# A macaron block (feed-forward, selective scan, feed-forward): which engine sums the state tiles, and how TensorE's banks in PSUM are shared

**Trace summary.** One profiled execution on the slowest core, in us unless ns is written; L12 is line 12 of the kernel. 1 busy time (PEld: TensorE's weight loads), 2 busy tenths in 40 slices (PEclk: granted clock), 3 DMA queues, 4 the chain that ended last, 5 costly groups with the idle time before them and its releaser, 6 DMA issues.

```text
span 892.5 us, 9728 instructions; the slowest of 8 cores (888.2 to 892.5 us)
## 1 busy us (share of the span) xinstructions
PE 705.6 (79%) x2900; PEld 439.9 (49%) x2900; DVE 801.4 (90%) x1051; ACT 491.3 (55%) x1018; POOL 486.4 (54%) x357
## 2 busy tenths in 40 slices
PE   0679998686679678886787797789598969889896
PEld 0356646444246455653355464436355645556664
DVE  6798878899999999998999999998999999999873
ACT  3736565873485455584586449657455445553331
POOL 2624313855367865585558956454985656560311
PEclk9999989798779789997999698898679988999998
DMA  8100010100000100000100110110001100100000
GB/s 260 10 0 2 0 38 0 48 24 25 25 24 12 37 24 24 25 25 24 38 24 12 36 36 25 30 26 24 30 25 41 30 25 30 36 7 7 12 13 19
DMA packets 20389, 25.65 MB, mean 29 GB/s; under 512 B 5536, under 2 KB 11552, under 8 KB 20336
## 3 DMA queue, kind: packets, MB, share of 16 engines
q1 hardware_dynamic: 20336, 25.02, 9.6%
HBM read 22.79 MB, written 2.23 MB: 28 GB/s over the span
## 4 chain that ended last, share of the span: by engine, by line
PE 33%; DVE 32%; issue 17%; ACT 12%; POOL 4%; DMA 1%; DVEq 0%; POOLq 0%; SPq 0%; ACTq 0%
DVE state L1419 11%; PE ps L1259 10%; PE ps L1286 6%; DVE y L1442 6%; PE ps L1195 6%; DVE conv L1365 3%; ACT ps L1018 2%; PE ps L1173 2%; PE ps L1205 2%; PE ps L1232 2%; POOL state L822 1%; ACT summed L915 1%; PE ps L1149 1%; PE ps L1271 1%; ACT kept L1040 1%
## 5 line engine op out<-in xcount | busy, mean ns | idle before, releaser
L822 POOL TENSOR_TENSOR state<-du,b_sb 128x1024 f32<-128x1024 f32 x128 | 306.1, 2413 | 175.4 <-PE ps L1195 163.8
L1419 DVE TENSOR_TENSOR_SCAN state<-ps,state 128x1024 f32<-128x1024 f32 x128 | 291.8, 2280 | 7.8 <-ACT ps L1018 7.4
L1195 PE MATMUL ps<-ident,state 128*128 128x128 f32 x1024 | 185.8, 311 | 99.2 <-DVE y L1442 74.6
L1195 PEld LDWEIGHTS ps<-ident,state 128*128 128x128 f32 x1024 | 132.8, 157 | 208.9 <-DVE y L1442 129.1
L1018 ACT ACTIVATE ps<-delta,a_neg 128x511 f32<-128x511 f32 x256 | 167.0, 682 | 119.4 <-DVE state L1419 117.9
L1259 PE MATMUL ps<-wgu,xqT 128*128 128x352 f32 x512 | 181.2, 482 | 12.3 <-ACT xqT L1055 6.6
L1442 DVE SCALAR_TENSOR_TENSOR y<-ps,csb,y 128x512 f32<-128x512 f32 x192 | 141.5, 737 | 22.8 <-PE ps L1195 22.3
L1259 PEld LDWEIGHTS ps<-wgu,xqT 128*128 128x128 f32 x512 | 93.9, 199 | 65.2 <-issue 27.5
L1286 PE MATMUL ps<-wd,hqT 128*128 128x256 f32 (+1 forms) x384 | 105.8, 412 | 6.9 <-ACT hqT L1093 6.8
L855 POOL TENSOR_TENSOR hq<-hq,h_scale 128x704 f32<-128x704 f32 x32 | 48.3, 1511 | 99.3 <-DVE hq L595 99.3
L1286 PEld LDWEIGHTS ps<-wd,hqT 128*128 128x128 f32 (+1 forms) x384 | 72.2, 201 | 36.3 <-issue 14.0
(11 more groups left out here) (149 smaller groups left out, 1007.7 us busy)
## 6 DMA issues: line engine op xcount, KB each, us to landing
b_sb<-b_rows SPq DMA_DIRECT2D x64, 256.0 KB, 3.1
tokens<-in_L_attn_x SPq DMA_DIRECT2D x4, 512.0 KB, 9.9
out<-tokens SPq DMA_DIRECT2D x16, 128.0 KB, 1.7
win<-in_L_attn_w_in SPq DMA_DIRECT2D x1, 1024.0 KB, 10.7
y<-in_L_ffn_w_down SPq DMA_DIRECT2D x1, 704.0 KB, 8.6
delta<-in_L_ffn_w_gate SPq DMA_DIRECT2D x1, 512.0 KB, 5.4
du<-in_L_ffn_w_up SPq DMA_DIRECT2D x1, 512.0 KB, 8.9
wout<-in_L_attn_w_out SPq DMA_DIRECT2D x1, 512.0 KB, 10.3
```

The costliest lines, as they stand in the source:

```text
L822: ins = G.tensor_tensor(state[:, m % NST, of, :], du[:, u % 2, of, :], b_sb[:, m % NB, :].unsqueeze(1).to_broadcast([P, ND // 2, UT]), ALU ...
L1195: last = T.transpose(bank(TURNED[k % len(TURNED)])[:, d * P:(d + 1) * P], state[:, m % NST, d, k * P:(k + 1) * P], ident[:, :])
L1419: V.tensor_tensor_scan(flat(state[:, m % NST, of, :]), flat(decay[:, at:at + ND // 2, :]), flat(state[:, m % NST, of, :]), 0.0, ALU.mult, ...
```

**Timings so far.**

| | before |
|---|---|
| time, median of 3 executions | 895.08 us |
| time of the profiled execution | 894.26 us |
| its span, slowest core (the cores: 888.2 to 892.5) | 892.5 us |
| DVE busy | 801.4 us (90%) |
| PE busy | 705.6 us (79%) |
| ACT busy | 491.3 us (55%) |
| POOL busy | 486.4 us (54%) |
| mean granted PE clock of that core | 0.898 |

**Computes.**

```python
# x: (16, 1024, 256) float32; D_INNER 512, D_STATE 16, feed-forward width 704
x = x + 0.5 * ffn(layernorm(x))
x = x + mixer(layernorm(x))
x = x + 0.5 * ffn(layernorm(x))

def ffn(x):        # fp4_linear rounds both operands to 8 levels, per block of 16 values
    h = silu(fp4_linear(x, w_gate)) * fp4_linear(x, w_up)
    return fp4_linear(h, w_down)

def mixer(x):      # returns out + residual
    x_ssm, x_gate = split(rmsnorm(x) @ w_in)
    u = silu(causal_conv(x_ssm, 4 taps))
    dt, B, C = split(u @ w_x)
    delta = softplus(dt @ w_dt + 2 * b_dt)
    # for each of 16 states n, over the time t:
    #   h[t] = exp(delta[t] * A[n]) * h[t-1] + delta[t] * u[t] * B[t, n]
    #   y[t] += C[t, n] * h[t]
    return ((y + u * D) * silu(x_gate)) @ w_out + x
```

**Modification.** Tile 2 of each step goes the way of tile 0: an ACT copy scaled by C and a matmul with the identity, into a second bank (banks 4 and 3). Bank 3, which the feed-forward's turning and its down projection used, is thus taken; turning of x and of the first part of h moves into the gate bank, the rest of h and the down projection into the up bank, in a fixed order of waits. The tanh is written into hm2, and its own tile th is gone. The scan is issued per channel block of 512 columns. The schedule's steps follow, and its candidates are ranked by replays in a model with randomly varied durations and delays.

```diff
-KEPT = (0,)
-MIX_BANK, TURNED, DECAY_BANKS = 5, (2,), (6, 7)
+KEPT = (0, 2)
+MIX_BANK, TURNED, DECAY_BANKS, KEPT_BANKS = 5, (2,), (6, 7), (4, 3)
...
-REPLAYS = ((0, 1.0), (1100, 1.15), (2200, 1.3))
+SHORT_LIST, REPLAYS = 12, ((0, 0), (450, 1), (900, 2), (1350, 3), (1800, 4), (2250, 5), (2700, 6), (3150, 7))
...
-    def replay(order, phase, late):
+    def replay(order, phase, seed):
+        rng = np.random.default_rng(seed)
+        off = dict(zip(steps, rng.uniform(0.98, 1.04, len(steps))))
+        late = dict(zip(steps, rng.uniform(0.75, 1.5, len(steps))))
...
-            plans.append((sum(replay(order, *how) for how in REPLAYS), len(plans), order))
+            plans.append((replay(order, *REPLAYS[0]), len(plans), order))
+    plans = [(sum(replay(order, *how) for how in REPLAYS), n, order) for _, n, order in sorted(plans)[:SHORT_LIST]]
...
                     if c >= NDEC:
-                        a.wait_ge(S["scan_done"], (c - NDEC) * 2 // ND + 1)
+                        a.wait_ge(S["scan_done"], c - NDEC + 1)
...
+                        at = KEPT.index(k)
                         if m:
-                            a.wait_ge(S["kept_sum"], m)
-                        A.activation(kept[:, :], bank(TURNED[k % len(TURNED)]), ACT.Copy, scale=csb[:, u % 2, k, NS + n:NS + n + 1])\
+                            a.wait_ge(S["kept_sum"], len(KEPT) * (m - 1) + at + 1)
+                        A.activation(kept[:, at, :], bank(TURNED[k % len(TURNED)]), ACT.Copy, scale=csb[:, u % 2, k, NS + n:NS + n + 1])\
                             .then_inc(S["kept_read"], 1)
...
                 def x_turn(i):
                     a.wait_ge(S["xqT_ps"], i + 1)
-                    A.activation(xqT[:, :, :].rearrange("p c t -> p (c t)"), b3[:, 0:KD * P], ACT.Copy)\
+                    A.activation(xqT[:, :, :].rearrange("p c t -> p (c t)"), gate_bank[:, 0:KD * P], ACT.Copy)\
                         .then_inc(S["xqT_sb"], 1)
...
                 def tanh_g(i, c):
                     a.wait_ge(S["gate_done"], CHUNKS * i + c + 1)
-                    if i:
-                        a.wait_ge(S["silu_done"], CHUNKS * (i - 1) + c + 1)
-                    A.activation(th[:, c * CHUNK:(c + 1) * CHUNK], gate_bank[:, 0:CHUNK], ACT.Tanh).then_inc(S["tanh_g_done"], 1)
+                    if i >= 2:
+                        a.wait_ge(S["h_rounded"], i - 1)
+                    A.activation(hm2[:, i % 2, c * CHUNK:(c + 1) * CHUNK], gate_bank[:, 0:CHUNK], ACT.Tanh).then_inc(S["tanh_g_done"], 1)
...
-                    A.activation(hqT[:, 0:4, :].rearrange("p c t -> p (c t)"), b3, ACT.Copy)\
+                    A.activation(hqT[:, 0:4, :].rearrange("p c t -> p (c t)"), gate_bank, ACT.Copy)\
...
-                    A.activation(hqT[:, 4, :], b3[:, 0:P], ACT.Copy)
-                    A.activation(hqT[0:rest, 5, :], b3[0:rest, P:2 * P], ACT.Copy).then_inc(S["hqT_sb"], 1)
+                    A.activation(hqT[:, 4, :], up_bank[:, 0:P], ACT.Copy)
+                    A.activation(hqT[0:rest, 5, :], up_bank[0:rest, P:2 * P], ACT.Copy).then_inc(S["hqT_sb"], 1)
...
-                            t.wait_ge(S["scan_done"], 2 * m + d * 2 // ND + 1)
+                            t.wait_ge(S["scan_done"], ND * m + d + 1)
...
                 def keep(m, k):
                     u, n = divmod(m, NS)
-                    t.wait_ge(S["kept_read"], m + 1)
+                    at = KEPT.index(k)
+                    t.wait_ge(S["kept_read"], len(KEPT) * m + at + 1)
                     if n == 0 and u:
-                        t.wait_ge(S["kept_out"], u)
-                    T.matmul(kept_bank, ident[:, :], kept[:, :], start=(n == 0), stop=(n == NS - 1))\
+                        t.wait_ge(S["kept_out"], len(KEPT) * (u - 1) + at + 1)
+                    T.matmul(bank(KEPT_BANKS[at]), ident[:, :], kept[:, at, :], start=(n == 0), stop=(n == NS - 1))\
...
-                    if i >= 3:
-                        t.wait_ge(S["ffn_done"], i - 2)
+                    if i:
+                        t.wait_ge(S["silu_done"], CHUNKS * i)
+                    if i >= 2:
+                        t.wait_ge(S["hqT_sb"], 2 * (i - 2) + 1)
                     for c in range(KD):
-                        last = T.transpose(b3[:, c * P:(c + 1) * P], xq2[:, i % 2, c * P:(c + 1) * P], ident[:, :])
+                        last = T.transpose(gate_bank[:, c * P:(c + 1) * P], xq2[:, i % 2, c * P:(c + 1) * P], ident[:, :])
...
+                    if up and i >= 2:
+                        t.wait_ge(S["ffn_done"], i - 1)
...
                 def h_turn(i):
                     t.wait_ge(S["hq_done"], i + 1)
-                    t.wait_ge(S["xqT_sb"], min(i + 3, NTILES))
                     if i:
-                        t.wait_ge(S["ffn_done"], i)
+                        t.wait_ge(S["hqT_sb"], 2 * i)
+                    if i + 1 < NTILES:
+                        t.wait_ge(S["silu_done"], CHUNKS * (i + 2))
                     hq = hq2[:, i % 2, :]
                     for c in range(4):
-                        last = T.transpose(b3[:, c * P:(c + 1) * P], hq[:, c * P:(c + 1) * P], ident[:, :])
+                        last = T.transpose(gate_bank[:, c * P:(c + 1) * P], hq[:, c * P:(c + 1) * P], ident[:, :])
                     last.then_inc(S["hqT_ps"], 1)
                 def h_turn_rest(i):
                     t.wait_ge(S["hqT_sb"], 2 * i + 1)
+                    if i:
+                        t.wait_ge(S["ffn_done"], i)
+                    if i + 1 < NTILES:
+                        t.wait_ge(S["h_done"], CHUNKS * (i + 2))
                     hq = hq2[:, i % 2, :]
-                    T.transpose(b3[:, 0:P], hq[:, 4 * P:5 * P], ident[:, :])
-                    T.transpose(b3[0:rest, P:2 * P], hq[:, 5 * P:FF], ident[:, :]).then_inc(S["hqT_ps"], 1)
+                    T.transpose(up_bank[:, 0:P], hq[:, 4 * P:5 * P], ident[:, :])
+                    T.transpose(up_bank[0:rest, P:2 * P], hq[:, 5 * P:FF], ident[:, :]).then_inc(S["hqT_ps"], 1)
...
-                        last = T.matmul(b3[:, D:2 * D], hqT[0:kk, k, :], wd[0:kk, k, :],
+                        last = T.matmul(up_bank[:, D:2 * D], hqT[0:kk, k, :], wd[0:kk, k, :],
...
-                def scan(m, half):
-                    of = slice(half * ND // 2, (half + 1) * ND // 2)
-                    at = (ND * m + half * ND // 2) % NDEC
-                    v.wait_ge(S["decay_done"], ND * m + of.stop)
-                    v.wait_ge(S["drive_done"], 2 * m + half + 1)
-                    V.tensor_tensor_scan(flat(state[:, m % NST, of, :]), flat(decay[:, at:at + ND // 2, :]),
-                                         flat(state[:, m % NST, of, :]), 0.0, ALU.mult, ALU.add)\
-                        .then_inc(S["scan_done"], 1)
+                def scan(m, d):
+                    c = ND * m + d
+                    v.wait_ge(S["decay_done"], c + 1)
+                    v.wait_ge(S["drive_done"], 2 * m + d * 2 // ND + 1)
+                    V.tensor_tensor_scan(state[:, m % NST, d, :], decay[:, c % NDEC, :], state[:, m % NST, d, :], 0.0,
+                                         ALU.mult, ALU.add).then_inc(S["scan_done"], 1)
...
-                def keep_out(u):
-                    v.wait_ge(S["kept_sum"], NS * (u + 1))
-                    for k in KEPT:
-                        V.tensor_tensor(y[:, u % 2, k, :], y[:, u % 2, k, :], kept_bank, ALU.add)\
-                            .then_inc(S["kept_out"], 1)
+                def keep_out(u, k):
+                    at = KEPT.index(k)
+                    v.wait_ge(S["kept_sum"], len(KEPT) * (NS * (u + 1) - 1) + at + 1)
+                    V.tensor_tensor(y[:, u % 2, k, :], y[:, u % 2, k, :], bank(KEPT_BANKS[at]), ALU.add)\
+                        .then_inc(S["kept_out"], 1)
...
-                        if i >= 2:
-                            v.wait_ge(S["h_rounded"], i - 1)
-                        V.scalar_tensor_tensor(hm[:, of], th[:, of], 1.0, gate_bank[:, 0:CHUNK], ALU.add, ALU.mult)\
+                        V.scalar_tensor_tensor(hm[:, of], hm[:, of], 1.0, gate_bank[:, 0:CHUNK], ALU.add, ALU.mult)\
```

More of the change, by code:

```diff
@@ L209, in schedule @@
         step("PE", 221, "x_turn", i, after=[("POOL", "x_step", i, "rescale"), ("PE", "gate_up", i - 1, GU_END),
-                                            ("DVE", "ffn_out", i - 3)] + [("ACT", "weight", "gate", 1, "place")] * (i == 0))
+                                            ("DVE", "h_step", i - 1, "silu", CHUNKS - 1), ("ACT", "h_turn", i - 2)] + [("ACT", "weight", "gate", 1, "place")] * (i == 0))
         step("ACT", 312, "x_turn", i, after=[("PE", "x_turn", i)])
@@ L216, in schedule @@
             last = ("up" if up else "silu", c - 1) if c else ("up" if up else "silu", CHUNKS - 1)
-            step("PE", 1185, "gate_up", i, piece, after=[("ACT", "x_turn", i), ("DVE", "h_step", i if c else i - 1, *last)] +
```

(44 more changed lines are left out.)

**After the run.** The kernel now needs 3.5% less time.

The changed kernel took 863.44 us (four executions, 861.83 to 864.95), the kernel before 894.89 us beside it. The ratio is 0.9651, 95% interval 0.9628 to 0.9674: faster by 31 us.

A forecast was written before the change was run, and what follows sets the result against it. DVE was taken to bound the kernel while the scans run. The sum was 895 - 26 (DVE work) - 2 (lighter chain) + 4 (crowding), or 871 us, said as 873 with doubts; range 857 to 892 us.

The forecast's parts named there:

- the tile itself: Second state tile summed without DVE: 64 of 192 accumulations go, 47.2 us; four more additions come back, 2.7 us.
- DVE's relief is the gain: While the scans run, DVE is the bound and hardly idles, so nearly all its 26 us net loss shortens the path.
- DVE's work at 26 us less: On DVE: 47.2 us of accumulations go, 2.7 us of additions and 19 us of scan splitting come; 26 us less net.
- The split of the scans at 19 us: On DVE, 128 scans become 256, each extra one costing about 0.15 us fixed: 19 us, perhaps half that.
- The lighter chain from exponential to scan, at 2 us: A 512-column scan starts after one exponential, not two, and frees its decay bank sooner: 2 us off; DVE waited 7 us.
- The fixed bank order of the feed-forward, with the rest of the crowding, at 4 us: Five feed-forward uses on two banks in fixed order, and two fuller engines waiting for each other more: 4 us added.
- TensorE's room: TensorE takes 128 more matmuls, up to 81.5 us, partly regained by higher clock and shorter state-turn waits; ends about 86% busy.
- The way to the other side, TensorE as the new bound at 905 us: Low-clock TensorE with 81 us more becomes the bound, and bank order stalls feed-forward turning: 905 us; slower overall had 0.06.

**Why the forecast held, and which of its sizes were off.**

The forecast was 873 us in a range of 857 to 892, faster by over 2% at 0.58; the time is 863.4 us, 3.5% faster. The main cause is the one named: VectorE (DVE) bounds the kernel, and 64 of its 192 accumulations went to ScalarE (ACT) and TensorE. That the total came so near is luck in part: the terms for the scans, for the feed-forward's banks and for the tile itself all missed, the first in sign, and their errors cancelled. Where a "median core" is given, it is the median of the eight cores' spans in the profiled execution: 890.0 us before, 858.4 us after.

**DVE's relief is the gain: right, and shown.** The accumulations on DVE fell from 141.5 to 94.0 us. DVE's busy time fell by 28.6 us (801.4 to 772.8), the span by 30.5 us. With 42.7 us of useless DVE work added to the changed kernel, and the new route of the tile kept, the median core took 40.6 us longer (899.0 against 858.4). With the tile itself put back on DVE it took 52.4 us longer (910.8).

**DVE's work at 26 us less: near, but put together differently.** By the rows, 47.5 us of accumulations went, 2.7 us of additions and 9.2 us of scans came: 35.6 us less. The total fell by 28.6 us only. Among the rest are two groups with the same work in both kernels that took 7.1 us more, for which the forecast had no term: a step of the rounding (33.4 us instead of 28.8) and the convolution (37.6 instead of 35.1).

**The split of the scans at 19 us: mis-sized.** The forecast took a fixed part of 0.15 us per instruction, from the difference between vector operations of 1024 and 2048 columns. A scan of 512 columns took 1203 ns, one of 1024 2280 ns, so the part that does not grow with columns is 126 ns in the records; but the records of neighbours overlap. In the timeline of the changed kernel on DVE (start, duration, last the count):

```profile
469.57 0.68 DVE L1468 TENSOR_TENSOR y<-y,ps 128x512 f32<-128x512 f32 x1
470.16 2.33 DVE L1440 TENSOR_TENSOR_SCAN state<-ps,state 128x512 f32<-128x512 f32 x2
```

Two scans back to back took 2.33 us, not 2.41, and they start 0.09 us before the addition ahead of them ends; over the 90 such pairs of this trace the median is 2.32 us, and the overlap 0.08. A split of neighbours therefore costs about 0.05 us, an estimated 6 us if all 128 are such, and the busy time of the scans rose by 9.2 us. The same overlap makes a removed accumulation worth about 0.66 us of DVE's time (0.737 less 0.08, an estimate) rather than 0.737. The Trainium skill, in "DVE: opcode table, instruction layouts, handler registers and perf-mode slots", section "6. Datapath and trigger behaviour", says that the built-in scan runs at half throughput; the traces agree, with 1077 ns for 512 more columns of scan against 545 ns from an addition of 512 columns to a product of 1024 (673 and 1218 ns).

**The lighter chain from exponential to scan, at 2 us: the short scans had the wrong sign.** The forecast made the short scans a net cost of 17 us, 19 for the split less 2 for the chain. In the changed kernel they were worth 17.7 us by the median core (876.1 with scans of 1024 columns); 4 of these hang on one instruction of 8.3 us that half the cores had with the long scans. In the kernel before, short scans alone made the median core 9.5 us longer, with 10.5 us more of DVE's work. Each of these kernels has an order of its own, and what the order did was not separated from what the scans did.

**The fixed bank order of the feed-forward, with the rest of the crowding, at 4 us: too small.** The two-bank feed-forward alone made the median core of the kernel before about 15 us longer (904.8 against 890.0), with DVE's work unchanged at 802.4 us; short scans and this together made it 20.8 us longer (910.8).

**The account.** Taken in the order banks, second tile, short scans, the median cores give +15, -29 and -18 us, together -32 us (the run of the banks alone was made on another chip than the one with long scans; the kernel before had median cores of 889.7 to 890.8 us on the first and 888.8 to 891.7 us on the second). The forecast's terms in the same order are +4, -44.5 and +17. In this order the tile was priced too high and the banks too low, and the scans had the wrong sign; that the sum came within 10 us is luck. Taken in the other order, with the short scans before the tile, it is +21 us for banks and short scans and -52 us for the tile: what the tile is worth depends on the length of the scans.

**TensorE's room: right in kind, a little better than forecast.** TensorE ended at 84% busy (forecast 86%) and DVE at 90% (forecast 88 to 89%). TensorE's summing matmuls cost 58.5 us more, but its mean granted clock rose from 0.898 to 0.962 on the profiled cores, and its 1024 state turns took 168.0 us instead of 185.8. Its queue had fewer waits: at the state turns 67.2 us instead of 99.2, since half the hand-overs are ACT's copy. This may be a part of what the second tile gave beyond DVE's work: with the tile back on DVE that wait was 101.5 us and DVE's idle time 104 us, 15 more than after the change; with only the DVE time put back 82.4 us and 96 us. Clock, waits and order changed together, and their shares were not separated.

**The way to the other side, TensorE as the new bound at 905 us, did not come.** No run reached it: DVE was the fullest engine in all of them.

**The better choice of the order gave nothing.** With the old choice the changed kernel gets the same order, and so does the kernel before with the new one.

**What to carry to other kernels.**

Where one engine is 94% busy in the steady part, price a change by what it takes from that engine from start to start, and then put the time back as idle work to see that it is the bound. Give each enabling part its own price too, and in more than one order: here freeing the bank cost 15 us alone, and cutting the scans cost 9.5 us alone but was worth 14 to 18 us once the second tile had left DVE. And compare a kernel built by a scheduler core by core, since the slowest core of the same program differed by 9 us between two profiles while the median core differed by 2.

**What the runs showed of the hardware that was not expected.**

DVE instructions whose inputs both lie in SBUF were held when they began behind GpSimd's (POOL's) product of delta\*u\*B; those with an input in PSUM were not. The timelines of the changed kernel on DVE, then on POOL:

```profile
430.69 0.72 DVE L1462 SCALAR_TENSOR_TENSOR y<-ps,csb,y 128x512 f32<-128x512 f32 x1
431.59 1.22 DVE L1440 TENSOR_TENSOR_SCAN state<-ps,state 128x512 f32<-128x512 f32 x1 [0.18 <-ACT ps L1023]
...
433.05 2.66 DVE L599 SCALAR_TENSOR_TENSOR hq<-hm,hq 128x704 f32<-128x704 f32 x1
```
```profile
430.28 4.68 POOL L827 TENSOR_TENSOR state<-du,b_sb 128x1024 f32<-128x1024 f32 x2 [3.91 <-PE ps L1201]
```

The rounding step took 2.66 us where its median is 0.889, and ended 0.75 us after POOL's products, so most of its own work came when they were over; the accumulation and the scan beside the same products took their usual 0.72 and 1.22 us. It is no single case: of the 32 instructions of this row on this core five met such a product, and each ended 0.75 us after a product had ended, whatever its length (0.96 to 2.66 us); the other 27 took 0.893 us at most. The 68 scans that lay wholly within such products took 1.204 us on average, the 95 that met none 1.203. The other way round it is POOL that takes longer: in the kernel before, a rounding step that began 0.38 us ahead of a product took its usual 0.89 us, and the product 2.72 us where its median is 2.36:

```profile
341.60 0.89 DVE L595 SCALAR_TENSOR_TENSOR hq<-hm,hq 128x704 f32<-128x704 f32 x1
```
```profile
341.98 2.72 POOL L822 TENSOR_TENSOR state<-du,b_sb 128x1024 f32<-128x1024 f32 x1 [2.50 <-PE ps L1195]
```

Such waits are counted as busy: the group of the held rounding step was 33.4 us after and 28.8 us before, so part of the gain was lost there (the two rows below, before and after). With scans of 1024 columns in the changed kernel one such instruction lay beside four products in a row and took 8.30 us; the four cores that had it took 878.1 to 880.5 us, the other four 869.4 to 874.0.

```profile
L594 DVE SCALAR_TENSOR_TENSOR hq<-hm,hq 128x704 f32<-128x704 f32 x32 | 28.8, 901 | 2.1 <-ACT hm L1075 2.1
```
```profile
L599 DVE SCALAR_TENSOR_TENSOR hq<-hm,hq 128x704 f32<-128x704 f32 x32 | 33.4, 1044 | 5.0 <-ACT hm L1081 4.9
```

The Trainium skill, in "GPSIMD Engine Reference", section "1. Specifications", says that GpSimd shares SBUF interfaces with VectorE, with contention for vector instructions that have two SBUF inputs; the traces agree, by the rows above. What it costs the kernel as a whole was not separated by a run.
